# A hyperbolic attention loop in another order on all engines, with the first two squares of each step made by ScalarE

## The chip, the core and the metric

The program runs on one NeuronCore of a Trainium2 chip. The engines are TensorE (PE: matmuls, PEld: its weight loads), VectorE (DVE), ScalarE (ACT), GpSimd (POOL) and the queue engine SyncE (SP). They run side by side, each in the order of its own instruction list, and wait for one another through counting semaphores. The metric is the device time of the program in microseconds, the median of several runs. SBUF is the working memory, PSUM the memory that TensorE writes.

## The reference

The input is 16 sequences of 256 tokens with 128 features, 4096 tokens in all, in float32. Two blocks follow, each with a layer norm ahead of it, one behind it and a residual.

```
q, k, v, importance, alpha = projections of layernorm(x)      # 16 heads of 8
qn, kn = q, k at unit length, times a scale;  q_hyp, k_hyp = expmap0(qn), expmap0(kn)
mdot  = max(q0*k0 - sum(qi*ki), 1 + 1e-6)
dist  = arccosh(mdot);  scores_hyper = -dist*dist / softplus(log_k)
scores = (1-alpha) * (q.k)/sqrt(8) + alpha * scores_hyper,  causal
y = softmax(scores) * spike_mask @ v;  out = y @ Wout.T + bout
x = x + layernorm(out)
then: top-1 of 8 experts, gelu feed-forward, layernorm, residual, layernorm, residual
```

The distance is the costly part: for each of 16 heads and each pair of a query and a key, arccosh(m) is computed as a logarithm of a sum of two square roots, its square is multiplied by a factor of the head and the query (`acb`, alpha over the curvature), and the product of q and k is added.

## The kernel before

The 32 tiles of 128 tokens are taken in pairs: one pair is one sequence of 256 tokens and one batch `b` of 16 (`NB`). A batch's score matrix is cut into six chunks `c` of 128 x 1024 elements (`CHUNKS`): chunks 0 and 1 hold the first tile's queries, eight heads of 128 columns each; chunks 2 to 5 the second tile's, four heads of 256 columns each.

The attention is a software pipeline of steps `s` = 0 to 16 (`steps`). A full step (`has_prev`, `has_two`, `work`) works on three batches at once: it makes the distances of batch `s`, the scores of batch `b = s-1`, and the sums over the values of batch `a = s-2`. For a chunk the work is, in this order:

- `produce(..., "floor")` on PE: the hyperbolic products into one of two PSUM tiles `score[0]`, `score[1]`. `floor` (in DVE's list `low(c)`): DVE clips them into `zb[c]`.
- ACT takes two square roots of them (L1450 into `za`, L1453 in place). The two are added: `add_roots` of chunks 0 and 1 on POOL (L705), of chunks 2 to 5 on DVE (L1781). `log` on ACT (L1396) makes the distance.
- one step later `square` on DVE (L1763) makes `v*acb*v`, one instruction per head; `produce(..., "mix")` on PE makes the q.k products with the mask into a score tile; `score_of` (in DVE's list `top(c)`, L1774) adds the two and finds each head's row maximum.
- `split_max` on POOL (five small instructions, L691 to L701) cuts the maxima into three bfloat16 terms; `turn_max` on PE and `evac_max` on ACT turn them into rows. `turn` on PE subtracts them and transposes the scores into `tra`, `exps` on ACT takes the exponentials in two halves `j`, `attend` on PE multiplies them with the values, also in two halves. `untangle` (PE) and `normalise` (DVE, L1747 to L1753) end a batch.

Which product goes into which of the two score tiles is set by the list that `items` returns: entry `pos` goes to tile `pos % 2`, and its matmuls wait until DVE has read entry `pos - 2` (`prod(pos)`). `c` counts within a kind.

POOL also makes the operands of the hyperbolic and plain products (HYP and EUC) of the batch `s+1`: `vectors` (L623 to L632), `upper` (L648, four instructions) and `lower` (L655, four instructions in two pairs), which SP's transposing DMAs then bring into `opd`; and it copies `acb` (`factors`, L664) and the values (`values`, L671). In the kernel before, `upper` and the `lower` pairs wait for DVE's squares (`x_ok`) or its sums (`z_ok`), although these write nothing that they read.

ACT's step has two parts, as its square roots and its logarithms need different function tables: first the twelve square roots of the six chunks, then `evac_max`, `log` and `exps`. All orders are written out by hand in `step` of each engine.

## Time and profile before

| | |
|---|---|
| median of 3 runs | 849.44 us (848.62 to 854.9) |
| profiled execution | 850.94 us, its span 848.9 us |
| VectorE busy | 737.2 us, 87% of the span |
| TensorE (matmul) busy | 618.5 us, 73% |
| ScalarE busy | 592.4 us, 70% |
| GpSimd busy | 581.0 us, 68% |

Busy times are shares of the whole span, which holds a projection at the start, the attention steps, and the feed-forward at the end. A row of the trace gives a start and a length in us, the engine, the line, the operation, what is written and read, the shape and the count of merged instructions. Lengths of neighbours on one engine overlap by some 0.1 us; what an instruction costs in a row of many is the distance from its start to the start of the next.

### The profile page before, as it was taken

What the parts mean: (1) busy time and instruction counts of PE and PEld (TensorE: products, weight loads), DVE (VectorE), ACT (ScalarE), POOL (GpSimd) and SP (SyncE); (2) the same over time, 40 slices, a digit from 0 to 9 for tenths busy, and PEclk for the clock granted to TensorE, in tenths of its full rate; (3) what the DMA queues carried; (4) which work ended last, traced back from release to release, by engine and by line L of the source; (5) the groups of instructions that cost most, each with busy time, mean ns of one, the idle gap of its engine ahead of it and who ended that gap; (6) DMA issues with size and microseconds to landing.
All of it is one profiled execution on the core that took longest, in us unless ns stands there. A gap on an engine that the chain in (4) does not pass through costs nothing. (4 is left out here: it accounts for less than half of the span.)

```text
span 848.9 us, 16957 instructions
## 1 busy us (share of the span) xinstructions
PE 618.5 (73%) x5202; PEld 495.1 (58%) x5202; DVE 737.2 (87%) x2388; ACT 592.4 (70%) x905; POOL 581.0 (68%) x1101
## 2 busy tenths in 40 slices
PE   3771147878788788798897888969799863299960
PEld 1430026656576576576676766757578763299950
DVE  4769999988999999999999999999989876068982
ACT  3769738796978978879789788796855531057762
POOL 5497347868778787777787787875653577217775
PEclk9985559899999999999999999999899865599995
DMA  4022012112021121111321311113300013765610
GB/s 119 1 51 49 0 13 39 26 26 51 17 35 27 26 51 26 27 27 26 51 26 26 51 26 26 27 26 79 101 9 1 2 64 135 243 203 170 201 55 20
DMA packets 86951, 46.20 MB, mean 54 GB/s; under 512 B 69947, under 2 KB 78526, under 8 KB 86864
## 3 DMA queue, kind: packets, MB, share of 16 engines
q1 hardware_dynamic: 84080, 38.72, 20.7%
q0 software_dynamic: 2784, 6.43, 2.1%
q8 instruction: 41, 0.67, 0.3%
q14 instruction: 46, 0.38, 0.2%
HBM read 20.72 MB, written 8.10 MB: 34 GB/s over the span
## 5 line engine op out<-in xcount | busy, mean ns | idle before, releaser
L1763 DVE SCALAR_TENSOR_TENSOR za<-za,acb 128x256 f32<-128x256 f32 (+1 forms) x512 | 200.6, 455 | 1.9 <-POOL acb L664 1.9
L1774 DVE CUSTOM_DVE_ANT_0 za<-score,za 128x256 f32<-128x256 f32 (+1 forms) x512 | 148.1, 351 | 2.4 <-issue 0.7
L956 PE MATMUL score<-opd 32*128 32x256 f16 (+1 forms) x1024 | 79.7, 254 | 87.5 <-DVE zb L1741 76.8
L1037 PE MATMUL yps<-pt,vone 128*72 128x128 f32 x1024 | 136.5, 291 | 0.0
L1037 PEld LDWEIGHTS yps<-pt,vone 128*72 128x72 f32 x1024 | 123.7, 154 | 8.6 <-issue 4.2
L1741 DVE TENSOR_SCALAR zb<-score 128x1024 f32<-128x1024 f32 x96 | 113.5, 1213 | 13.3 <-PE score L956 13.2
L1015 PE MATMUL tra<-ident,za 128*128 128x128 f32 x768 | 121.0, 282 | 0.0
L956 PEld LDWEIGHTS score<-opd 32*128 32x128 f16 x1024 | 30.4, 94 | 131.1 <-DVE zb L1741 103.1
L1450 ACT ACTIVATE za<-zb 128x1024 f32<-128x1024 f32 x96 | 100.2, 1043 | 6.5 <-DVE zb L1741 6.4
L1453 ACT ACTIVATE zb<-zb 128x1024 f32<-128x1024 f32 x96 | 101.5, 1057 | 3.0
L1010 PE MATMUL tra<-mrow,pick 128*128 128x256 bf16 (+1 forms) x512 | 76.0, 253 | 36.1 <-ACT pt L1403 16.1
L1396 ACT ACTIVATE za<-za 128x1024 f32<-128x1024 f32 x96 | 101.5, 1062 | 0.0
L705 POOL TENSOR_TENSOR za<-za,zb 128x1024 f32<-128x1024 f32 x32 | 75.2, 2372 | 35.6 <-DVE za L1763 33.7
L1410 ACT ACTIVATE mrow<-yps 12x128 bf16<-12x128 bf16 (+1 forms) x96 | 25.8, 269 | 97.8 <-PE yps L995 97.1
L1015 PEld LDWEIGHTS tra<-ident,za 128*128 128x128 f32 x768 | 90.9, 146 | 1.6
L655 POOL TENSOR_TENSOR stk<-vec,stk 128x256 f16<-128x256 f32 x128 | 86.3, 696 | 1.9
L1781 DVE TENSOR_TENSOR za<-za,zb 128x1024 f32<-128x1024 f32 x64 | 78.5, 1230 | 0.0
L1403 ACT ACTIVATE pt<-tra 128x512 f32<-128x512 f32 x128 | 69.8, 597 | 4.3 <-PE tra L1015 2.9
L1010 PEld LDWEIGHTS tra<-mrow,pick 128*128 128x128 bf16 x512 | 43.4, 101 | 47.5 <-issue 38.7
L648 POOL TENSOR_SCALAR stk<-vec 128x256 f16<-128x256 f32 x128 | 49.8, 416 | 24.4 <-DVE za L1763 23.7
L698 POOL TENSOR_TENSOR mrest<-mrest,mterm 128x4 f32<-128x4 f32 (+1 forms) x96 | 52.6, 548 | 7.7
L691 POOL CAST mterm<-mxs 128x4 bf16<-128x4 f32 (+1 forms) x96 | 23.9, 249 | 42.2 <-DVE mxs L1774 20.4
(267 smaller groups left out, 1334.7 us busy)
## 6 DMA issues: line engine op xcount, KB each, us to landing
za<-in_w SPq DMA_DIRECT2D x39, 256.0 KB, 3.2
za<-rows_d SPq DMA_DIRECT2D x39, 132.0 KB, 2.3
rows_d<-vec SPq DMA_DIRECT2D x9, 132.0 KB
out_x<-zb,za POOLq DMA_INDIRECT x39, 2.5
xin<-in_x SPq DMA_DIRECT2D x1, 512.0 KB, 4.7
opd<-stk SPq DMA_TRANSPOSE x32, 4.3
rows_d<-big,zb POOLq DMA_INDIRECT x32, 2.4
big<-in_wo SPq DMA_DIRECT2D x1, 256.0 KB
```

What stands on the lines that cost most here:

```text
L655: last = nc.gpsimd.tensor_tensor(low, given, high, ALU.subtract)
L956: last = nc.tensor.matmul(bank2[:, col:col + width], opd[32 * r:32 * r + 32, par, kind, 0, tt, g, :], opd[32 * r:32 * r + 32, par, kind, 1 ...
L1010: nc.tensor.matmul(tra[j][:, n * width:(n + 1) * width].rearrange("p (t q) -> p t q", q=P), pick[nh][:, head:head + 1].broadcast_to([P, P] ...
L1015: last = nc.tensor.matmul(tra[j][:, n * P:(n + 1) * P], za[:, par, c, j * 512 + n * P:j * 512 + (n + 1) * P], ident[:, :], start=False, st ...
L1037: last = nc.tensor.matmul(yps[0:YW, col:col + P], vflat[:, par, t, first:first + YW], weights_of(b, k)[:, n, :], start=(k == 0 and n == 0) ...
L1396: nc.scalar.activation(za[:, par, c, :], za[:, par, c, :], ACT.Ln).then_inc(l_ok, 1)
L1450: nc.scalar.activation(za[:, par, c, :], zb[:, c, :], ACT.Sqrt, scale=0.5 / (HS * HS)).then_inc(s1_ok, 1)
L1453: nc.scalar.activation(zb[:, c, :], zb[:, c, :], ACT.Sqrt, bias=1.0, scale=0.5 / (HS * HS)).then_inc(s_ok, 1)
L1741: V.tensor_scalar(zb[:, c, :], bank2[:, :], M_MIN * HS * HS, -HS * HS, ALU.max, ALU.add).then_inc(w_ok, 1)
L1763: last = V.scalar_tensor_tensor(v, v, acb[:, par, tt * H + h:tt * H + h + 1], v, ALU.mult, ALU.mult)
L1774: last = V.tensor_tensor_reduce(out=v, in0=bank2[:, col:col + width], in1=v, scale=1.0, scalar=-3.0e38, op0=ALU.add, op1=ALU.max, accum_ou ...
L1781: V.tensor_tensor(za[:, par, c, :], za[:, par, c, :], zb[:, c, :], ALU.add).then_inc(z_ok, 1)
```

## The change

`square` of the chunks 0 and 1 is divided (`SQ = 2`): ACT squares the logarithm, and DVE multiplies the whole chunk by `acb` in one instruction instead of eight. The six chunks' `floor` and `mix` entries alternate in another order (`MIXED`: F0 F1 M0 F2 F3 M1 F4 F5 M2 M3 M4 M5, where all F came first), so which score tile an entry uses changes too. The lists of DVE, ACT, PE and POOL for a full step are written in another order; `turn` and `attend` can be issued in halves. On POOL all waits for `z_ok` and that for `x_ok` ahead of `upper` are gone; the one ahead of the first `add_roots` stays.

```diff
-                return [("floor", c) for c in range(NC_)] + [("mix", c) for c in range(NC_)]
+                kinds = [iter(range(NC_)), iter(range(NC_))]
+                return [(("floor", "mix")[k], next(kinds[k])) for k in MIXED]
...
 # POOL, step
                 if build:
-                    pool.wait_ge(x_ok, b * NC_ + 1)
                     upper(s + 1, HYP)
+                split_max(b, bpar, 0)
+                factors(s, par, False)
+                pool.wait_ge(x_ok, b * NC_ + 2)
+                add_roots(s, par, 0)
+                if build:
                     lower(s + 1, HYP, 0, 2)
-                if work:
-                    pool.wait_ge(x_ok, b * NC_ + 2)
-                    add_roots(s, par, 0)
-                    add_roots(s, par, 1)
-                split_max(b, bpar, 0)
+                add_roots(s, par, 1)
                 split_max(b, bpar, 1)
-                if build:
-                    pool.wait_ge(z_ok, s * ZV + 1)
-                    lower(s + 1, HYP, 2, 4)
                 split_max(b, bpar, 2)
                 if build:
-                    pool.wait_ge(z_ok, s * ZV + 2)
+                    lower(s + 1, HYP, 2, 4)
+                split_max(b, bpar, 3)
+                values(s, par, False)
+                split_max(b, bpar, 4)
+                split_max(b, bpar, 5)
+                if build:
                     upper(s + 1, EUC)
...
 # ACT
+            def square(s, par, c):
+                act.wait_ge(ln_ok, s * SQ + c + 1)
+                v = za[:, par, c, :]
+                nc.scalar.activation(v, v, ACT.Square).then_inc(q_ok, 1)
...
 # DVE, square of c < SQ, and step
+                    v = za[:, par, c, :].rearrange("p (r g w) -> p r g w", r=2, w=width)
+                    a = acb[:, par, tt * H:(tt + 1) * H].rearrange("p (g r) -> p r g", r=4)
+                    a = a[:, rows[0]:rows[0] + 2, quads[0]:quads[0] + n]
+                    V.tensor_tensor(v, v, a.unsqueeze(3).broadcast_to([P, 2, n, width]), ALU.mult).then_inc(x_ok, 1)
...
+ new order: square 0, low 0, low 1, square 1, top 0, low 2, low 3, top 1, low 4, square 2, low 5, top 2,
+            square 3, square 4, add 2, top 3, top 4, add 3, square 5, add 4, top 5, add 5, normalise
...
 # PE, step
                     if has_two:
-                        turn(a, par, 5)
                         attend(a, par, 2)
+                        turn(a, par, 5, (0,))
                     prod(4)
                     prod(5)
+                    prod(6)
+                    prod(7)
+                    turn_max(b, bpar, 0)
                     if has_two:
                         attend(a, par, 3)
-                    prod(6)
-                    prod(7)
+                        turn(a, par, 5, (1,))
+                    prod(8)
+                    prod(9)
+                    prod(10)
                     if has_two:
                         attend(a, par, 4)
-                    prod(8)
-                    turn_max(b, bpar, 0)
...
 # PE, turn_y (behind the last full step)
-                pe.wait_ge(y_ok, 2 * n + 2)
+                pe.wait_ge(y_ok, NB - 2 if n == 0 else 2 * n + 2)
```

The order on POOL around the step's start, in the kernel before. L671 is `values`, L648 `upper` (HYP), L655 the first pair of `lower`, L705 the two `add_roots`, L691 the head of the first `split_max`.

```order
L671 COPY vone<-big 128x16x8 [waits pv_ok]
L671 COPY vone<-big 128x16x8
L648 TENSOR_SCALAR stk<-vec 128x16x16 [waits opd_ok,tok_step,x_ok]
L648 TENSOR_SCALAR stk<-vec 128x32x8
L648 TENSOR_SCALAR stk<-vec 128x16x16
L648 TENSOR_SCALAR stk<-vec 128x32x8
L655 TENSOR_TENSOR stk<-vec,stk 128x16x16 [waits tok_step]
L655 TENSOR_TENSOR stk<-vec,stk 128x32x8
L705 TENSOR_TENSOR za<-za,zb 128x1024 [waits s_ok,x_ok]
L705 TENSOR_TENSOR za<-za,zb 128x1024 [waits s_ok]
L691 CAST mterm<-mxs 128x8 [waits sc_ok,mt_ps]
```

The same place in the changed kernel, where L654 is `upper`, L697 to L707 `split_max`, L670 `factors`, L711 `add_roots` and L661 `lower`:

```order
L654 TENSOR_SCALAR stk<-vec 128x16x16
L654 TENSOR_SCALAR stk<-vec 128x32x8
L697 CAST mterm<-mxs 128x8 [waits mt_ps,tok_step,sc_ok]
L699 TENSOR_TENSOR mrest<-mxs,mterm 128x8 [waits mt_step]
L702 CAST mterm<-mrest 128x8 [waits mt_step]
L704 TENSOR_TENSOR mrest<-mrest,mterm 128x8 [waits mt_step]
L707 CAST mterm<-mrest 128x8 [waits mt_step]
L670 COPY acb<-acf 128x32 [waits x_ok]
L711 TENSOR_TENSOR za<-za,zb 128x1024 [waits s_ok,x_ok]
L661 TENSOR_TENSOR stk<-vec,stk 128x16x16
L661 TENSOR_TENSOR stk<-vec,stk 128x32x8
L711 TENSOR_TENSOR za<-za,zb 128x1024 [waits s_ok]
```

The first `split_max` stands ahead of the two sums now, the sums are apart with a `lower` pair between them, and the work on EUC operands and `vectors` has moved from the middle of the step to its end, behind the last `split_max`:

```order
L707 CAST mterm<-mrest 128x4 [waits mt_step]
L654 TENSOR_SCALAR stk<-vec 128x16x16 [waits opd_ok,tok_step]
L654 TENSOR_SCALAR stk<-vec 128x32x8
L654 TENSOR_SCALAR stk<-vec 128x16x16
L654 TENSOR_SCALAR stk<-vec 128x32x8
L661 TENSOR_TENSOR stk<-vec,stk 128x16x16 [waits tok_step]
L661 TENSOR_TENSOR stk<-vec,stk 128x32x8
L661 TENSOR_TENSOR stk<-vec,stk 128x16x16
L661 TENSOR_TENSOR stk<-vec,stk 128x32x8
L629 TENSOR_TENSOR vec<-big 128x2x128 [waits toke_ok,tok_step]
L631 COPY vec<-big 128x2x128
```

Between the last `split_max` of one step and the first of the next POOL now has 18 instructions: four `upper`, four `lower`, six of `vectors` and four `upper`. Before these were 17, with the two long sums among them.

On PE, the place of the first `turn_max` (L994 reading `mterm`) in the changed kernel. L1036 is `attend(a, 3)`, L1009 and L1014 `turn(a, 5)`, second half, and the L955 with L963 behind them are `prod(8)`, the q.k products of chunk 2.

```order
L955 MATMUL score1<-opd 128x256 [waits sc_ok]
L955 MATMUL score1<-opd 128x256 x3
L994 MATMUL yps<-identb,mterm 24x128 [waits mr_ok,mt_ok]
L1036 MATMUL yps<-pt,vone 72x128 [waits exp_ok]
L1036 MATMUL yps<-pt,vone 72x128 x3
L1036 MATMUL yps<-pt,vone 72x128 [waits exp_ok]
L1036 MATMUL yps<-pt,vone 72x128 x3
L1009 MATMUL tra1<-mrow,pick4 128x256 [waits exp_ok,mr_ok,sc_ok]
L1009 MATMUL tra1<-mrow,pick4 128x256
L1014 MATMUL tra1<-ident,za 128x128 x4
L955 MATMUL score0<-opd 128x256 [waits w_ok]
L955 MATMUL score0<-opd 128x256 x3
```

Before, the products of chunk 2 stood ahead of the first `turn_max`, and nothing of `attend` or `turn` stood between it and the next product:

```order
L956 MATMUL score0<-opd 128x256 [waits sc_ok]
L956 MATMUL score0<-opd 128x256 x3
L964 MATMUL score0<-maskb,identb 128x2x128 x2
L995 MATMUL yps<-identb,mterm 24x128 [waits mr_ok,mt_ok]
L956 MATMUL score1<-opd 128x256 [waits sc_ok]
L956 MATMUL score1<-opd 128x256 x3
L964 MATMUL score1<-maskb,identb 128x2x128 x2
```

## Rows read from the trace of the kernel before

**Rows 1.** Busy time by engine in one step of the loop (us, then busy time and count).

```profile
core 0: us, PE busy (x) PEld busy (x) DVE busy (x) ACT busy (x) POOL busy (x), PEclk, DMA share, GB/s
348.50:382.70 34.20, 29.02 (x262) 22.96 (x262) 33.62 (x109) 28.87 (x40) 26.98 (x58) 0.95 0.17 32
```

**Rows 2.** Waits of DVE in the three steps from 348.5: us, times, longest.

```profile
DVE zb L1741 <- PE score L956: 1.4, 3, 0.5
```

**Rows 3.** Timeline of DVE in one step: start, length, line, operation.

```profile
349.65 3.01 DVE L1763 SCALAR_TENSOR_TENSOR za<-za,acb 128x128 f32<-128x128 f32 x8
352.59 2.34 DVE L1741 TENSOR_SCALAR zb<-score 128x1024 f32<-128x1024 f32 x2
354.85 2.59 DVE L1763 SCALAR_TENSOR_TENSOR za<-za,acb 128x128 f32<-128x128 f32 x8
357.37 2.34 DVE L1741 TENSOR_SCALAR zb<-score 128x1024 f32<-128x1024 f32 x2
...
363.14 1.67 DVE L1763 SCALAR_TENSOR_TENSOR za<-za,acb 128x256 f32<-128x256 f32 x4
364.72 1.22 DVE L1781 TENSOR_TENSOR za<-za,zb 128x1024 f32<-128x1024 f32 x1
365.86 0.42 DVE L1774 CUSTOM_DVE_ANT_0 za<-score,za 128x256 f32<-128x256 f32 x1
...
367.23 2.12 DVE L1763 SCALAR_TENSOR_TENSOR za<-za,acb 128x256 f32<-128x256 f32 x4
```

**Rows 4.** Timeline of ACT: two evacuations, one logarithm, the next row.

```profile
365.39 1.08 ACT L1403 ACTIVATE xin<-tra 128x512 f32<-128x512 f32 x2
366.36 1.06 ACT L1396 ACTIVATE za<-za 128x1024 f32<-128x1024 f32 x1
```

**Rows 5.** Timeline of POOL in the same step.

```profile
348.71 0.62 POOL L623 TENSOR_TENSOR vec<-big 128x256 f32<-128x256 f32 x1
...
351.30 0.70 POOL L671 COPY vone<-big 128x128 f32<-128x128 f32 x2
352.76 1.51 POOL L648 TENSOR_SCALAR stk<-vec 128x256 f16<-128x256 f32 x4 [0.76 <-DVE za L1763]
354.35 1.37 POOL L655 TENSOR_TENSOR stk<-vec,stk 128x256 f16<-128x256 f32 x2
357.52 4.68 POOL L705 TENSOR_TENSOR za<-za,zb 128x1024 f32<-128x1024 f32 x2 [1.80 <-DVE za L1763]
...
364.64 1.35 POOL L696 CAST mterm<-mrest 128x8 bf16<-128x8 f32 x1 [0.17 <-POOL mrest L693]
...
366.58 1.30 POOL L655 TENSOR_TENSOR stk<-vec,stk 128x256 f16<-128x256 f32 x2
...
381.35 0.19 POOL L691 CAST mterm<-mxs 128x4 bf16<-128x4 f32 x1 [0.91 <-POOL stk L655]
...
382.75 0.21 POOL L664 COPY acb<-acf 128x32 f32<-128x32 f32 x1
```

**Rows 6.** The squares in 367.1 to 369.3 alone: least, median and greatest ns.

```profile
L1763 DVE SCALAR_TENSOR_TENSOR za<-za,acb x4: 470/471/931, 367.2 to 368.9; 128x256 f32<-128x256 f32 x4
```

**Rows 7.** Timeline of PE in the same step.

```profile
372.00 1.97 PE L1037 MATMUL yps<-pt,vone 128*72 128x128 f32 x16
373.80 0.38 PE L1010 MATMUL tra<-mrow,pick 128*128 128x256 bf16 x2
...
374.46 0.38 PE L1010 MATMUL tra<-mrow,pick 128*128 128x256 bf16 x2
...
375.21 0.39 PE L956 MATMUL score<-opd 32*128 32x256 f16 x4
...
375.86 0.22 PE L995 MATMUL yps<-identb,mterm 128*12 128x128 bf16 x1
```

**Rows 8.** Timeline of PE: another `attend` of the same step.

```profile
360.55 3.54 PE L1037 MATMUL yps<-pt,vone 128*72 128x128 f32 x16
```

**Rows 9.** Busy time by engine ahead of and in that stretch (columns as in Rows 1).

```profile
357.10:360.50 3.40, 1.86 (x22) 0.84 (x21) 3.35 (x11) 3.37 (x4) 2.98 (x2) 1.00 0.00 0
360.50:364.00 3.50, 3.50 (x17) 3.15 (x15) 3.50 (x29) 3.42 (x5) 3.00 (x7) 0.52 0.01 2
```

More of the change, by code:

```diff
@@ L57, in sandwich @@
     ZV = NC_ - ZP
+    SQ = 2
     YW = H // 2 * (D + 1)
@@ L1003, in turn @@
                 pe.wait_ge(mr_ok, b * NC_ + c + 1)
-                for j in range(2):
+                for j in halves:
                     k = 2 * c + j
@@ L1026, in attend @@
                     pe.wait_ge(v_ok, 2 * b + 2)
-                for j in range(2):
+                for j in halves:
                     k = 2 * c + j
@@ L1142, in step @@
+                    turn(b, bpar, 0, (1,))
+                    turn_max(b, bpar, 2)
+                    turn(b, bpar, 1, (0,))
+                    if has_two:
+                        attend(a, par, 5, (1,))
+                    turn(b, bpar, 1, (1,))
+                    turn(b, bpar, 2, (0,))
+                    prod(11)
+                    produce(s + 1, 1 - par, build, True, 0, free=(s, users[-2]))
+                    turn_max(b, bpar, 3)
+                    turn(b, bpar, 2, (1,))
                     if has_two:
@@ L1143, in step @@
                         untangle(a)
-                    turn_max(b, bpar, 2)
                     attend(b, bpar, 0)
-                    turn(b, bpar, 2)
-                    prod(11)
-                    turn_max(b, bpar, 3)
-                    attend(b, bpar, 1)
-                    turn(b, bpar, 3)
-                    produce(s + 1, 1 - par, build, True, 0, free=(s, users[-2]))
-                    turn_max(b, bpar, 4)
+                    turn(b, bpar, 3, (0,))
+                    turn_max(b, bpar, 4)
@@ L1153, in step @@
+                    turn(b, bpar, 3, (1,))
+                    produce(s + 1, 1 - par, build, True, 1, free=(s, users[-1]))
+                    attend(b, bpar, 1, (0,))
+                    turn_max(b, bpar, 5)
+                    attend(b, bpar, 1, (1,))
                     turn(b, bpar, 4)
-                    produce(s + 1, 1 - par, build, True, 1, free=(s, users[-1]))
-                    turn_max(b, bpar, 5)
                     return
@@ L1395, in log, with exps @@
                     act.wait_ge(z_ok, s * ZV + c - ZP + 1)
-                nc.scalar.activation(za[:, par, c, :], za[:, par, c, :], ACT.Ln).then_inc(l_ok, 1)
-            def exps(b, c):
-                for j in range(2):
+                v = za[:, par, c, :]
+                nc.scalar.activation(v, v, ACT.Ln).then_inc(ln_ok if c < SQ else l_ok, 1)
+            def square(s, par, c):
+                act.wait_ge(ln_ok, s * SQ + c + 1)
+                v = za[:, par, c, :]
+                nc.scalar.activation(v, v, ACT.Square).then_inc(q_ok, 1)
+            def exps(b, c, halves=(0, 1)):
+                for j in halves:
                     k = 2 * c + j
@@ L1500, in step @@
                     evac_max(s - 1, 0)
-                if has_two:
-                    exps(s - 2, 5)
-                for c in range(NC_):
-                    log(s, par, c)
-                    if has_two and c == 1:
-                        feature_y(s - 2)
-                    if has_prev and c < 4:
-                        evac_max(s - 1, c + 1)
-                    if has_prev and c < 5:
-                        exps(s - 1, c)
-                if has_prev:
-                    evac_max(s - 1, 5)
+                    if has_two:
+                        exps(s - 2, 5)
+                    evac_max(s - 1, 1)
+                    log(s, par, 0)
+                    exps(s - 1, 0, (0,))
+                    square(s, par, 0)
+                    evac_max(s - 1, 2)
+                    exps(s - 1, 0, (1,))
+                    exps(s - 1, 1, (0,))
+                    log(s, par, 1)
+                    exps(s - 1, 1, (1,))
+                    if has_two:
+                        feature_y(s - 2)
+                    log(s, par, 2)
+                    exps(s - 1, 2, (0,))
+                    evac_max(s - 1, 3)
+                    log(s, par, 3)
+                    exps(s - 1, 2, (1,))
+                    log(s, par, 4)
+                    evac_max(s - 1, 4)
+                    exps(s - 1, 3)
+                    log(s, par, 5)
+                    evac_max(s - 1, 5)
+                    square(s, par, 1)
+                    exps(s - 1, 4)
+                else:
+                    for c in range(NC_):
+                        log(s, par, c)
+                        if c < SQ:
+                            square(s, par, c)
             steps(act, step)
@@ L1996, in step @@
                         factors_tail(2)
[L1997 to L2000 removed]
                     top(2)
                     square(b, bpar, 3)
+                    square(b, bpar, 4)
+                    add_roots(s, par, 2)
+                    top(3)
+                    top(4)
                     add_roots(s, par, 3)
[L2004 to L2005 removed]
+                    square(b, bpar, 5)
                     add_roots(s, par, 4)
[L2007 to L2008 removed]
+                    top(5)
                     add_roots(s, par, 5)
```

52 lines of the change are left out of this document (21 added, 31 removed).

## The prediction, as it was put on record before the changed kernel ran

> **What bounds the kernel now.** I read the busy times of one step first, then VectorE's waits, then the timelines of the four engines over the same step. A full step takes 34.2 us, and VectorE (DVE) is busy for 33.6 of them [rows 1]; in three steps it waits 1.4 us in all, each time for a score product [rows 2]. ScalarE (ACT) is busy 28.9 us, the matmuls 29.0, GpSimd (POOL) 27.0 [rows 1]. So the loop goes at DVE's pace, and all else hangs on it. The program has 15 steps of this kind (1 to 15); what a step gains or loses counts 15 times.
>
> **Part 1: the divided squares.** DVE now spends 2.94 and 2.52 us on the squares of chunks 0 and 1 (349.65 to 352.59, 354.85 to 357.37) [rows 3]. In their place come two TENSOR_TENSOR of 128x1024. No row has one with a broadcast factor; the sum of two SBUF operands of that size takes 1.14 us from start to start (364.72 to 365.86) [rows 3]. That is the lower bound, today's 2.5 the upper one; I take 1.14, since the shape is the same and only the stride of one input differs. DVE's step falls by 5.46 - 2.28 = 3.2 us to 30.4. In this are 0.5 us that one group of the other squares lost (below), so 29.9 us without any collision. ACT gets two Squares at the price of a logarithm, 0.97 us from start to start (the step from 365.39 to 366.36 is the pair of evacuations, the logarithm's own length is 1.06) [rows 4]: 28.9 + 1.9 to 2.1 = 30.8 to 31.0 us. The order of the instructions shows no further table load. If nothing else held the loop it would go at 31 us.
>
> **Part 2: the chain through POOL and PE.** The new order closes a loop that the old one did not have. I count from E, the end of DVE's `top(5)`, which is the last maximum of a step.
>
> - POOL starts the last `split_max` 0.2 us later. It costs 1.4 us (381.35 to 382.75) [rows 5]. Its first and its last instruction now meet a two-operand DVE instruction of 1.2 us (add 5, then square 0), and such a meeting holds POOL up: a CAST of 0.2 us took 1.35 beside the sum at 364.72 [rows 3, 5]. I put 0.9 us for each: 3.4 us after E.
> - `upper` 1.6 us (352.76 to 354.35), two `lower` pairs of 1.3, held up once by square 1 (0.7), `vectors` 2.6 (348.71 to 351.30), `upper` again 1.6, the first `split_max` 1.4, small waits between them 0.4 [rows 5]: together 10.9. The first split ends 14.4 us after E, though its maxima (`top(0)`) lie there from about 8.5 on.
> - PE waits for it at the first `turn_max`. Behind this stand `attend(a, 3)`, 1.80 us, half a `turn`, 0.66, and only then the product that `top(2)` reads, 0.7 [rows 7]. With 0.4 us for the semaphores and `turn_max`: 3.6 us. So `top(2)` can start 18.0 us after E.
> - From `top(2)` to the next E, DVE has four tops of 1.37 (365.86 to 367.23), three squares of 1.58 (363.14 to 364.72), three sums of 1.14 [rows 3]: 13.6 us.
>
> That loop is 31.6 us long. DVE's own work between E and `top(2)` is only 29.9 - 13.6 = 16.3, so it would idle 1.7 us there.
>
> **Part 3: who meets whom at the memory.** Row 6 shows four squares of the same size, three of 470 ns and one of 931: the slow one starts at 367.2 while POOL's two-operand `lower` pair (366.58 to 367.88) is under way [rows 5, 6]. A DVE instruction with two SBUF operands waits for a two-operand POOL instruction to end, and afterwards they alternate. DVE's clipping and its tops, which read PSUM, are not touched: POOL's two sums run beside them at 4.68 us for both [rows 3, 5]. In the new order `add_roots(0)` follows the first split: it starts at E + 14.6 and holds for 2.3 us (half of 4.68). Square 2 of DVE would by its own work start at 16.3 - 1.15 (low 5) - 1.58 = E + 13.5; two stalls ahead of it (PE is still at `turn(a, 4)` when `low(0)` sets the first product free, and `attend(a, 2)` stands ahead of the product for `low(3)`) I estimate at 0.6, from attend's 1.8 and turn's 0.66 twice [rows 7]. So it runs from 14.1, one or two of its four instructions get through, the rest wait until 16.9 and then alternate with a `lower` pair of 1.3 us: done at 18.7, `low(5)` at 19.9. `top(2)` thus starts 1.9 us later than the chain through PE alone would let it. The second sum then falls beside `low(5)` and `top(2)` and costs nothing. Squares 3 to 5 and the sums meet splits and the other `lower` pair: between 0 and 2.3 us, I take 1.2, from the one loss of 0.46 in row 6 for some three meetings. The sum is 31.6 + 1.9 + 1.2 = 34.7 us a step, 0.5 over today's 34.2. The 1.9 is the upper bound of what the first meeting costs; the lower one is the 0.46 of row 6, with which a step would be 33.3 us and the program 834. I take the upper one, since the sum on POOL is one instruction 3.5 times as long as the `lower` that made the 0.46.
>
> "The shared pair is an exclusive lock, not a bandwidth split", says the Trainium skill (SBUF — State Buffer, section "SBUF: two separate sides"): whichever starts first has it for the whole instruction and the other one blocks. The trace agrees where it can be seen (931 ns against 470); no row shows a sum of POOL in the way of a square. By the rule the step would be the 34.7 us, by the 0.46 us of the row the 33.3.
>
> **Edits that cost nothing.** POOL now has the operands of HYP ready some 24 us after E, and PE wants them transposed for the next step's first product at about 30; between nothing and 2 us of waiting on PE there, which reaches DVE only if it is longer than the tops that lie between, so I count nothing. ACT's row of `evac_max(1)`, the logarithms and exponentials has some 3 us of slack if a step takes 34.7; if the loop were faster, ACT would bind at 31. The new wait of `turn_y(0)` comes once, beside other work: at most 1 us. The last batch's two squares fall on DVE in the drain: 3.2 us less, of which I count half, as that stretch waits for several engines.
>
> **The sum.** 15 x 0.5 = +7.5, ends -1.5: +6 us. The profiled execution took 850.94 us (span 848.9), 1.5 above the median of 849.44. On the median that is 855.4, so 855 us. A measurement here tells about 1% (8.5 us) from no change.
>
> **Rivals.**
>
> 1. *The collisions mostly miss.* Square 2 is through before the sum on POOL starts, and the second sum meets `top(2)`. For it: the distance is 0.5 to 1 us only, and the two stalls ahead of square 2 are my estimate. Against it: with square 2 out of the way, `top(2)` starts at 18.0 and square 3 at 19.4, in the middle of the second sum (18.2 to 20.6). A step of 31.6 + 1.0 = 32.6 us gives 15 x -1.6 - 1.5 = -25.5, so 824 us. Chance 0.32, between 812 and 840.
> 2. *The PE clock falls on the chain (slower).* PE has little to do between `low(2)`'s product and the wait for the first split. Ahead of 360.5 the matmuls were busy 1.86 of 3.4 us, and then the granted clock was 0.52, which is the level of 1.2 GHz, and `attend` took 3.54 us where 1.97 is usual [rows 7 to 9]. Today this hides behind DVE. In the new order `attend(a, 3)`, `turn` and the product would be 3.16 us at full clock and some 5.7 at half: `top(2)` at E + 20.5 instead of 19.9, and PE late again for square and top behind it, as `turn_max(1)` stands behind two more products. It decides when a PE chain at half speed is longer than DVE's blocked squares, and it then gives 35.5 us or more, 15 x 1.3 - 1.5 = +18, so 867 and up. Chance 0.14.
> 3. *ACT alone binds.* POOL's chain is shorter than I add up, and no two-operand instructions meet: 31 us a step, 15 x -3.2 - 1.5 = -49.5, so 800 us. It needs 0.6 us less on the loop and no collision at all. Chance 0.04.
> 4. The forecast itself: the 3.2 us that DVE is spared return as idle time ahead of `top(2)` and as squares that wait. Chance 0.50, 843 to 866: the range comes from 0 to 2.3 us for the meetings of part 3 (34.0 to 35.3 a step).
>
> **How the numbers follow.** Faster by over 1% (under 841): rival 1 but for its edge, 0.29, and rival 3, 0.04: 0.33. Slower by over 1% (over 858): rival 2, 0.14, and the upper part of the forecast's range, 0.19: 0.33. Within: 0.31 of the forecast and 0.03 of rival 1: 0.34. Both signs hold much, so the forecast's own range is 843 to 866, and the one that should hold the time 8 times in 10 is 822 to 872; left out are rival 3, the faster quarter of rival 1 and half of rival 2.
>
> **What would show it.** DVE's busy time per step near 31 to 32 us with 2 to 3 us idle, ended by PE's product ahead of `top(2)`; the group of squares with lengths up to 2.5 us; POOL's first `split_max` starting more than 5 us after its `top(0)`; the broadcast product at 1.2 us; ACT with idle time ahead of its `evac_max`. I would be wrong if DVE's idle time per step is below 1 us (rival 1), if the squares stay under 0.5 us beside POOL's sums (no lock), or if the product with the broadcast factor takes 2 us.

## The result and the profile after

The changed kernel took 871.41 us (870.57 to 874.36, 4 runs) where the kernel before took 850.78 beside it: a ratio of 1.0243 [1.0194, 1.0292], so 2.4% slower. The profiled execution's span is 868.9 us. The time lies inside the stated range of 822 to 872, but at its very edge. It is 16 us above the forecast of 855, outside the forecast's own range of 843 to 866, and among the times that rival 2 named (867 and up).

Page of the changed kernel, busy time by engine and two groups (line, operation, count, busy us, mean ns of one, idle before and its main releaser):

```profile
PE 638.7 (74%) x5202; PEld 508.2 (58%) x5202; DVE 729.7 (84%) x2164; ACT 633.0 (73%) x937; POOL 601.0 (69%) x1101
...
L1813 DVE CUSTOM_DVE_ANT_0 za<-score,za 128x256 f32<-128x256 f32 (+1 forms) x512 | 148.1, 350 | 24.4 <-PE score L963 21.7
...
L1802 DVE SCALAR_TENSOR_TENSOR za<-za,acb 128x256 f32<-128x256 f32 x256 | 151.9, 657 | 0.0
...
L1797 DVE TENSOR_TENSOR za<-za,acb 128x1024 f32<-128x1024 f32 x32 | 40.2, 1256 | 12.6 <-ACT za L1409 12.6
```

VectorE is busy for 729.7 us, 7.5 less than before, although the division should have spared it 3.2 a step, 48 in all. The four undivided squares of a step (L1802, 16 instructions) run at 657 ns each, where one alone takes 470 [rows 6]. VectorE also idles: 24.4 us ahead of its tops and 12.6 ahead of the new broadcast product. Busy time by engine in three neighbouring steps of the changed kernel:

```profile
494.00:527.60 33.60, 27.45 (x243) 21.19 (x241) 32.16 (x97) 30.49 (x41) 29.36 (x58) 0.92 0.17 32
527.60:564.70 37.10, 33.44 (x274) 26.78 (x273) 33.91 (x96) 30.93 (x41) 27.91 (x58) 0.84 0.17 30
564.70:601.60 36.90, 30.32 (x274) 23.29 (x272) 35.86 (x96) 32.27 (x43) 28.03 (x58) 0.91 0.16 30
```

The steps are not alike. From 207 us on, the distance from one `normalise` to the next goes 33.6, 37.2, 36.9, 35.7 us and then the same again, for eleven steps; the mean of the twelve steps before the last is 36.0, against 34.6 in the kernel before (34.3 once its loop has settled). So a step costs 1.3 us more on the mean, 20 us over 15 steps, for the 20.6 us of the medians. In these steps, the last included (38.9 us long, 34.1 before), the means split so: the six squares took VectorE 12.15 us a step before and 12.17 now (two products 2.44, four groups 9.73), and its idle time rose from 1.1 to 2.6 (without the last step from 1.0 to 2.1). All means of squares and idle time below are of these thirteen steps. **The whole saving of the division came back as squares that wait, and idle time came on top.**

The 33.6 us step is the one that the prediction walks through. VectorE in it, from the last `top(5)` on (start, length, line, operation):

```profile
492.48 0.41 DVE L1813 CUSTOM_DVE_ANT_0 za<-score,za 128x256 f32<-128x256 f32 x1
...
494.91 1.22 DVE L1797 TENSOR_TENSOR za<-za,acb 128x1024 f32<-128x1024 f32 x1
496.04 2.35 DVE L1772 TENSOR_SCALAR zb<-score 128x1024 f32<-128x1024 f32 x2
...
501.53 1.22 DVE L1772 TENSOR_SCALAR zb<-score 128x1024 f32<-128x1024 f32 x1
...
506.87 3.77 DVE L1802 SCALAR_TENSOR_TENSOR za<-za,acb 128x256 f32<-128x256 f32 x4
510.56 1.21 DVE L1772 TENSOR_SCALAR zb<-score 128x1024 f32<-128x1024 f32 x1
512.67 0.42 DVE L1813 CUSTOM_DVE_ANT_0 za<-score,za 128x256 f32<-128x256 f32 x1 [0.90 <-PE score L963]
```

And POOL beside it:

```profile
505.82 0.19 POOL L697 CAST mterm<-mxs 128x8 bf16<-128x8 f32 x1 [0.19 <-DVE mxs L1813]
...
507.10 0.29 POOL L707 CAST mterm<-mrest 128x8 bf16<-128x8 f32 x1 [0.17 <-POOL mrest L704]
...
507.77 2.58 POOL L711 TENSOR_TENSOR za<-za,zb 128x1024 f32<-128x1024 f32 x1
510.31 1.48 POOL L661 TENSOR_TENSOR stk<-vec,stk 128x256 f16<-128x256 f32 x2
511.76 2.36 POOL L711 TENSOR_TENSOR za<-za,zb 128x1024 f32<-128x1024 f32 x1
```

E is 492.9. `top(0)` is done at 501.5, E + 8.6 (8.5 was said); the first split ends at 507.4, E + 14.5 (14.4); the first sum starts at E + 14.9 (14.6) in the middle of square 2, which begins at 506.87 (E + 14.0, said 14.1). Three squares get through, the fourth waits: 3.77 us for the group. `top(2)` starts at E + 19.8 (19.9).

That last mark agrees by luck. The walk had `top(2)` wait for the blocked squares (19.9) and had PE's chain done at 18.0. In the trace the squares and `low(5)` are done earlier, at 511.8 (E + 18.9), and VectorE then waits 0.90 us for PE's product. PE from the first `turn_max` on:

```profile
507.45 0.23 PE L994 MATMUL yps<-identb,mterm 128*24 128x128 bf16 x1 [1.18 <-POOL mterm L707]
507.61 2.87 PE L1036 MATMUL yps<-pt,vone 128*72 128x128 f32 x16
510.27 0.63 PE L1009 MATMUL tra<-mrow,pick 128*128 128x256 bf16 x2
510.70 1.06 PE L1014 MATMUL tra<-ident,za 128*128 128x128 f32 x4
```

From the end of the split to the start of `top(2)` it is 5.3 us where 3.6 were said: `attend(a, 3)` takes 2.66 us from start to start for 1.80, half a `turn` 1.42 for 0.66. The granted clock over 507.6 to 512.5 is 0.65; in the 3.4 us ahead of the split's end the matmuls were busy for 0.79. So in the one step that the prediction walks through, the slow PE chain of rival 2 ended last, and not the squares.

What the walk did not hold is the next step. PE at the end of this one:

```profile
524.85 0.41 PE L955 MATMUL score<-opd 32*128 32x128 f16 x8 [1.89 <-DMA opd<-stk]
...
526.89 2.93 PE L1036 MATMUL yps<-pt,vone 128*72 128x128 f32 x16
```

PE waits 1.89 us for the operands of HYP. From 170 to 640 us (time, how often, longest) it does so in four steps, among them each of the 33.6 us steps:

```profile
PE score L955 <- DMA opd<-stk: 7.0, 4, 1.9
```

The chain of waits through it (start, length, what):

```profile
519.48 0.65 POOL stk L661
...
520.47 4.24 DMA opd<-stk
524.71 0.14 issue
524.85 0.41 PE score L955 x8
```

POOL's second `lower` pair of HYP now stands behind the second sum and two splits; the transposing DMA adds 4.24 us. Behind this wait the granted clock is 0.66 over 5 us and an `attend` takes 2.93 us (1.97 at full clock, rows 7), and then VectorE waits three times in a row for `low(1)`, square 1 and `top(0)`, 0.94 + 1.46 + 0.56 us.

The squares of chunk 2 in the two following steps (least, median, greatest ns):

```profile
L1802 DVE SCALAR_TENSOR_TENSOR za<-za,acb x4: 473/900/2584, 543.3 to 547.5; 128x256 f32<-128x256 f32 x4
L1802 DVE SCALAR_TENSOR_TENSOR za<-za,acb x4: 886/1520/2560, 578.6 to 582.3; 128x256 f32<-128x256 f32 x4
```

The groups take 4.6 and 6.2 us instead of the 1.7 of four squares alone. In the first they meet a `lower` pair and the second sum (from 544.7). In the second POOL's first sum has begun 0.5 us ahead of them and its second one at 582.1, so that every one of the four waits for something.

### The profile page after: what moved, and what is told of

Same layout as the page of the kernel before. It is cut to its first block, busy times and chain, and to the rows that moved or that the text cites. A ratio compares the mean times of both kernels' runs of the same rounds, so it can differ in the third digit from the quotient of the medians.

```text
span 868.9 us, 16838 instructions
## 1 busy us (share of the span) xinstructions
PE 638.7 (74%) x5202; PEld 508.2 (58%) x5202; DVE 729.7 (84%) x2164; ACT 633.0 (73%) x937; POOL 601.0 (69%) x1101
## 4 chain that ended last, share of the span: by engine, by line
PE 33%; DVE 29%; POOL 15%; issue 11%; DMA 3%; ACT 2%; POOLq 0%; SPq 0%; DVEq 0%; ACTq 0%
PE yps L1036 13%; DVE za L1802 10%; DVE za L1813 7%; PE tra L1014 6%; POOL out_x L887 4%; DVE zb L1772 3%; POOL rows_d L776 3%; PE tra L1009 3%; PE score L955 3%; DMA opd<-stk 3%; POOL zb L782 2%; PE score L963 2%; POOL stk L661 2%; DVE za L1820 2%; PE score L1270 1%
## 5 line engine op out<-in xcount | busy, mean ns | idle before, releaser
L1813 DVE CUSTOM_DVE_ANT_0 za<-score,za 128x256 f32<-128x256 f32 (+1 forms) x512 | 148.1, 350 | 24.4 <-PE score L963 21.7
L955 PE MATMUL score<-opd 32*128 32x128 f16 (+1 forms) x1024 | 81.5, 260 | 110.4 <-DVE zb L1772 59.7
L1036 PE MATMUL yps<-pt,vone 128*72 128x128 f32 x1024 | 155.1, 313 | 0.0
L1802 DVE SCALAR_TENSOR_TENSOR za<-za,acb 128x256 f32<-128x256 f32 x256 | 151.9, 657 | 0.0
L1036 PEld LDWEIGHTS yps<-pt,vone 128*72 128x72 f32 x1024 | 138.9, 169 | 4.4
L955 PEld LDWEIGHTS score<-opd 32*128 32x128 f16 x1024 | 30.7, 95 | 163.4 <-DVE zb L1772 77.2
L1014 PE MATMUL tra<-ident,za 128*128 128x128 f32 x768 | 123.8, 287 | 0.0
L661 POOL TENSOR_TENSOR stk<-vec,stk 128x256 f16<-128x256 f32 x128 | 102.1, 823 | 1.5
L697 POOL CAST mterm<-mxs 128x4 bf16<-128x4 f32 (+1 forms) x96 | 37.3, 388 | 86.2 <-DVE mxs L1813 58.8
L1014 PEld LDWEIGHTS tra<-ident,za 128*128 128x128 f32 x768 | 93.6, 149 | 2.0
L711 POOL TENSOR_TENSOR za<-za,zb 128x1024 f32<-128x1024 f32 x32 | 77.9, 2438 | 7.4 <-ACT zb L1466 7.4
L1416 ACT ACTIVATE pt<-tra 128x512 f32<-128x512 f32 x128 | 73.2, 596 | 8.6 <-PE tra L1014 6.1
L1009 PE MATMUL tra<-mrow,pick 128*128 128x256 bf16 (+1 forms) x512 | 78.4, 258 | 1.1 <-ACT xin L1416 0.4
L707 POOL CAST mterm<-mrest 128x4 bf16<-128x4 f32 (+1 forms) x96 | 42.7, 445 | 16.1 <-POOL mrest L704 16.1
L887 POOL DMA_INDIRECT out_x<-zb,za x39 | 43.0, 1102 | 13.8 <-issue 11.0
L1797 DVE TENSOR_TENSOR za<-za,acb 128x1024 f32<-128x1024 f32 x32 | 40.2, 1256 | 12.6 <-ACT za L1409 12.6
```

The costliest lines, as they stand in the source:

```text
L661: last = nc.gpsimd.tensor_tensor(low, given, high, ALU.subtract)
L955: last = nc.tensor.matmul(bank2[:, col:col + width], opd[32 * r:32 * r + 32, par, kind, 0, tt, g, :], opd[32 * r:32 * r + 32, par, kind, 1 ...
L1009: nc.tensor.matmul(tra[j][:, n * width:(n + 1) * width].rearrange("p (t q) -> p t q", q=P), pick[nh][:, head:head + 1].broadcast_to([P, P] ...
L1014: last = nc.tensor.matmul(tra[j][:, n * P:(n + 1) * P], za[:, par, c, j * 512 + n * P:j * 512 + (n + 1) * P], ident[:, :], start=False, st ...
L1036: last = nc.tensor.matmul(yps[0:YW, col:col + P], vflat[:, par, t, first:first + YW], weights_of(b, k)[:, n, :], start=(k == 0 and n == 0) ...
L1802: last = V.scalar_tensor_tensor(v, v, acb[:, par, tt * H + h:tt * H + h + 1], v, ALU.mult, ALU.mult)
```

## The experiments

Each ratio is to runs of the kernel before on the same chip; `+` and `-` are against the changed kernel unless another base is named. The experiments ran on several chips, where the kernel before had medians of 849 to 855 us, so a difference in us between kernels of two chips is good to a few us only.

### The division alone, in the old order

```diff
 # base: the kernel before
+    SQ = 2        # and the divided square of DVE, ACT's square(s, par, c) behind exps(s - 1, c) for c < 2
```

> The kernel before with the divided squares alone: ScalarE squares chunks 0 and 1 behind their logarithms, VectorE multiplies each with acb in one instruction; all orders, waits and score tiles as before. Theory 'collisions' (the changed kernel loses its gain because GpSimd's long sums meet VectorE's squares): here the sums still start behind the squares of chunks 0 and 1, so VectorE keeps the 3.2 us per step, a step takes 31.5 to 32.5 us, the program 810 to 825 us. Rival 'the division itself costs' (ScalarE at 31 us a step with its waits, or the broadcast product, binds): 845 us or more.

868.96 us, 1.0181 [1.0107, 1.0254]. The theory misses by over 40 us, and the rival's time, 845 or more, holds: with all orders as they were, VectorE is busy for 2.5 us less a step (33.5 to 31.0), ScalarE makes two squares more, and the kernel is slower. A step is 36.2 us. VectorE's waits in three steps:

```profile
DVE zb L1752 <- PE score L959: 11.8, 6, 2.1
DVE za L1793 <- PE score L967: 2.9, 5, 0.9
```

So something other than VectorE goes at 34 us a step in the old order, and the reading on which the prediction starts ("the loop goes at DVE's pace") is at most half true. ACT shows it. In the kernel before, from one load of the square roots' table to the next:

```profile
384.36 1.28 ACT L1450 ACT_TABLE_LOAD   x1
...
398.00 1.28 ACT L1455 ACT_TABLE_LOAD   x1
...
399.58 1.09 ACT L1403 ACTIVATE xin<-tra 128x512 f32<-128x512 f32 x2
...
418.57 1.28 ACT L1450 ACT_TABLE_LOAD   x1
```

The same in the old order with the division:

```profile
393.68 1.28 ACT L1459 ACT_TABLE_LOAD   x1
407.32 1.28 ACT L1464 ACT_TABLE_LOAD   x1
...
408.91 1.09 ACT L1412 ACTIVATE xin<-tra 128x512 f32<-128x512 f32 x2
...
429.27 1.28 ACT L1459 ACT_TABLE_LOAD   x1
```

The twelve roots take 13.64 us in both. Only then come the last exponentials of a batch, only with them is PE's next `turn` free, PE then works through a list of some 15 us (`turn`, `attend`, `turn_max`, products), and its last transposes release ACT's last exponentials, ahead of the next roots. Every engine repeats once in a step, so the length alone says nothing; what counts is that there is next to no wait in it. In the kernel before the roots follow one another without a gap, PE waits 0.51 us ahead of `turn` and then runs without a wait from 400.33 to 414.0. So this loop is full at 34.2 us, as VectorE's is, and takes 35.6 with the division. The difference lies behind the second table load: 20.6 us before, 22.0 now. PE there, first in the kernel before and then with the division:

```profile
400.33 0.38 PE L1010 MATMUL tra<-mrow,pick 128*128 128x128 bf16 x4 [0.51 <-ACT xin L1403]
...
401.75 0.23 PE L995 MATMUL yps<-identb,mterm 128*24 128x128 bf16 x1
```

```profile
409.65 0.58 PE L1013 MATMUL tra<-mrow,pick 128*128 128x128 bf16 x4 [4.14 <-ACT xin L1412]
...
412.29 0.23 PE L998 MATMUL yps<-identb,mterm 128*24 128x128 bf16 x1
```

As VectorE frees the score tiles earlier, PE is done with its products at 405.5 and stands still for 4.14 us, and the two halves of `turn` behind that take 2.64 us instead of 1.42; the granted clock over them is 0.52, the level of 1.2 GHz, against 1.00. That accounts for 1.2 of the 1.4 us. It is read from one step of each trace; no run kept PE busy in that gap, so that the clock is the cause of the whole loss (1.8%, 15 to 18 us) is not shown.

### The two squares of ScalarE elsewhere, in the old order

```diff
 # base: the division alone
-                    if c < SQ:
-                        square(s, par, c)          # behind exps(s - 1, c)
+                    if c in (2, 3):
+                        square(s, par, c - 2)      # ahead of evac_max(s - 1, c + 1)
```

> The kernel before with the divided squares alone, and ScalarE's two squares placed where it waits in the profile of before (ahead of evac_max 3 and 4) instead of right behind exps 0 and 1. Theory 'ScalarE's place': the 18 us that the division cost in the old order are its two squares standing ahead of rows that PE waits for; here they fill gaps, and a step goes to 32.5 to 34 us: 825 to 845 us. Rival 'ScalarE's sum of work in the chain with PE and VectorE': 860 us or more wherever the squares stand.

867.63 us, 1.0182 [1.0121, 1.0243]: nothing changes. The rival's time holds, but not its reason, ScalarE's sum of work: the chain of waits from 394 to 432 us, in this kernel as in the one before it, goes through the roots, the exponentials and PE's list, and neither of the two squares is in it.

### The order alone, squares undivided

```diff
-    SQ = 2
+    SQ = 0                    # and the two square(...) of ACT left out
```

> The changed kernel with undivided squares (eight instructions on VectorE for chunks 0 and 1, none on ScalarE). Theory 'collisions': the new order costs by itself; two groups of 2.1 to 2.9 us instead of 1.2 each add 2 to 3 us of VectorE work per step, of which its idle time ahead of the tops takes up to 1: 895 to 910 us. Rival 'PE and its clock set the step' (VectorE has idle time that hides the squares): under 885 us.

899.63 us, 1.0542 [1.0466, 1.0617]. Page of this kernel:

```profile
L1800 DVE SCALAR_TENSOR_TENSOR za<-za,acb 128x256 f32<-128x256 f32 (+1 forms) x512 | 253.8, 562 | 0.0
```

The squares are 253.8 us, 53 more than the 200.6 of the same 512 instructions before, 3.5 us for each of 15 steps, and VectorE is idle for 0.9 us a step only. **The new order by itself costs 5.4%, and squares that meet POOL's work account for all of it.** In it the division is worth 28 us (899.6 to 871.4; 25 by the two ratios); in the old order it costs 15 to 18.

### POOL's first sum behind square 2

```diff
-                pool.wait_ge(x_ok, b * NC_ + 2)
+                pool.wait_ge(x_ok, b * NC_ + 3)
                 add_roots(s, par, 0)
```

> The changed kernel with one number changed: GpSimd's first sum waits for square 2 (x_ok b*6+3 instead of b*6+2). Theory 'collisions': the group of square 2 falls from 3.8 to 6.3 us to about 1.7, the sums start 1 to 2 us later and the second one meets squares 3 and 4 instead, so 1 to 2 us of some 3 are won per step: 845 to 858 us. Rival 'PE and its clock': the time ahead of top(2) stays, only as idle time: 866 to 875 us.

878.28 us, 1.0318 [1.0236, 1.0400]: above the change by 0.7%, though the two intervals overlap, and outside both expectations. The squares fell from 9.73 to 7.83 us a step, as meant, but VectorE's idle time rose from 2.6 to 4.7. In three steps:

```profile
POOL za L711 <- DVE za L1802: 11.6, 3, 4.7
```

POOL now waits 3.9 us a step for square 2, and the `lower` pairs, splits and DMAs behind it come that much later. PE waits for the operands of HYP, from 170 to 640 us:

```profile
PE score L955 <- DMA opd<-stk: 26.1, 12, 2.8
```

In the changed kernel that was 7.0 us in four. A meeting that is avoided by waiting costs at least as much here as the meeting.

### The product of chunk 2 ahead of the first `turn_max`

```diff
                     prod(7)
+                    prod(8)
                     turn_max(b, bpar, 0)
                     ...
                         turn(a, par, 5, (1,))
-                    prod(8)
```

> The changed kernel with the product of chunk 2 (prod 8) issued ahead of the first turn_max, so that it no longer stands behind attend(a,3) and half a turn. Rival 'PE chain': the idle time ahead of top(2), 0.9 to 2.1 us in two steps of four, goes, and the step with it: 855 to 862 us. Theory 'collisions': top(2) comes earlier and square 3 then meets the second sum on GpSimd, which it now just misses: 866 to 873 us.

864.81 us, 1.0138 [1.0052, 1.0223], 6.6 us less than the change (9 by the ratios, whose intervals overlap). VectorE's idle time falls by 0.7 us a step, and the squares rise by 0.15. The number lies between the two expectations, and the trace speaks for the PE chain: little of the idle time came back as meetings.

### PE kept busy

```diff
+                    for _ in range(3 if prev and c >= 4 else 0):
+                        products(score[pos % 2], par, HYP, c, False)
                     products(score[pos % 2], par, HYP, c, False).then_inc(m_ps, 1)
```

> The changed kernel, with the products of floors 4 and 5 issued four times each (same operands, same result), which keeps TensorE busy for some 2 us of the 3 us in which it waits ahead of the first split. Theory 'clock': the granted clock no longer falls on attend(a,3), the long steps (37 us) come near the short one (33.6 us), the program goes to 845 to 860 us. Theory 'chain' (PE is late because it does everything one behind the other, at any clock): the three more products delay the tops by 0 to 0.5 us a step: 871 to 880 us.

867.22 us, 1.0157 [1.0079, 1.0234]: between the two expectations, and not told apart from the change, as the intervals overlap. The added products lengthen PE's list and lift its clock at once (mean granted clock 0.856 against 0.848), so this run does not tell the clock's share.

### The two sums back on VectorE

```diff
-    ZP = 2
+    ZP = 0                    # add_roots(0) and (1) leave POOL
                     square(b, bpar, 2)
+                    add_roots(s, par, 0)
                     low(5)
+                    add_roots(s, par, 1)
```

> The changed kernel with the sums of chunks 0 and 1 made by VectorE (2.3 us more on it per step) and none by GpSimd (4.7 us less). Theory 'collisions': VectorE's four groups of squares fall from 9.7 to under 7.2 us per step, and GpSimd's chain from the last maxima to the second split is 2.4 us shorter: 850 to 865 us. Rival 'chain through PE': VectorE's time goes up by 2.3 us in a step it bounds: 875 us or more.

857.02 us, 1.0072 [1.0041, 1.0103], 14 us less than the change, though VectorE does two sums more (2.5 us a step). The 16 squares fall from 9.73 to 7.54 us a step, 2.2 us, which alone would not pay for the sums. The rest is idle time, down from 2.6 to 1.1: POOL's list is shorter by the sums, and PE's waits for the operands of HYP fall from 7.0 us in all to 0.7. This run does not part the meetings from the shorter list.

### The operands of HYP early

```diff
                 add_roots(s, par, 0)
                 if build:
-                    lower(s + 1, HYP, 0, 2)
+                    lower(s + 1, HYP, 0, 4)
                 add_roots(s, par, 1)
                 ...
-                if build:
-                    lower(s + 1, HYP, 2, 4)
```

> The changed kernel with all four lower of HYP ahead of the second sum, so that the transposing DMAs land 5 to 6 us earlier. Theory 'operands late': PE's wait for the next batch's first product (up to 1.9 us, on the chain in every second or third step) goes, and what stands behind it in PE's list comes earlier: 855 to 866 us. Rival: the second sum, the splits and ScalarE's logarithms come 1.3 us later and cost as much: 869 to 878 us.

855.61 us, 1.0068 [1.0037, 1.0099]. Two instructions of 0.65 us, moved ahead of one sum, give back 16 us (15 by the ratios), as much as taking both sums off POOL. The wait for the DMA is gone, and so is the pattern of four: each step from 169 to 588 us is 34.9 us. The waits themselves were 7.0 us. Of the 1.1 us that a step became shorter (the twelve steps before the last), 0.5 are squares that wait less, 0.3 idle time of VectorE, and the rest its sums and products. The edit also puts the second sum one `lower` pair later, and no run parts that from the earlier operands. What is left is VectorE's wait ahead of `top(2)`; PE there:

```profile
391.98 0.28 PE L992 MATMUL yps<-identb,mterm 128*24 128x128 bf16 x1 [0.96 <-POOL mterm L707]
392.19 3.69 PE L1034 MATMUL yps<-pt,vone 128*72 128x128 f32 x16
...
397.09 0.39 PE L953 MATMUL score<-opd 32*128 32x256 f16 x4
```

and the busy times around (columns as in rows 1):

```profile
388.20:392.10 3.90, 1.20 (x10) 0.34 (x9) 3.90 (x20) 3.84 (x5) 3.12 (x12) 0.77 0.49 89
392.10:395.90 3.80, 3.80 (x19) 3.59 (x19) 3.80 (x4) 3.38 (x4) 3.80 (x4) 0.50 0.00 0
```

This is rival 2: the matmuls are busy 1.20 of 3.90 us, then `attend(a, 3)` runs at the level of 1.2 GHz for 3.69 us, and `top(2)` comes 1.7 us late. It is there in the next steps too, in one degree or another (2.96 us at 427.0, 3.63 at 461.9).

### HYP early, and what is left

Four more kernels on that base: with `prod(8)` ahead of the first `turn_max`; with the first split earlier; and each of them with chunk 1's sum on VectorE.

```diff
 # hyp_split0: POOL, end of the step
+                if work and s < NB - 1:
+                    split_max(s, par, 0)        # and no longer at the start of step s + 1
                 vectors(s + 2)
 # sum1: ZP = 1, POOL's add_roots(s, par, 1) left out; DVE
+                    add_roots(s, par, 1)
                     top(2)
```

**HYP and `prod(8)`**

> Both single edits together: the four lower instructions of HYP ahead of the second sum, and prod(8) ahead of the first turn_max. With the first alone the step is 34.9 us and the program 855.6; VectorE still waits 1.7 us ahead of top(2), because attend(a, 3) took 3.69 us at the lower clock level with a turn behind it, both ahead of the product. Theory 'the PE chain ahead of top(2) is the rest of it': 1.0 to 1.7 us a step less, 832 to 843, and VectorE's wait ahead of top(2) gone. Rival 'the time comes back as meetings': top(2) earlier puts squares 3 and 4 into POOL's second sum, the gain is 0 to 0.5 us a step, 848 to 857, with the group of squares 3 and 4 longer than its 3.8 us. If the two edits' gains simply add (-15.8 and -6.6), 849.

857.58 us, 1.0053 [1.0033, 1.0073]. The wait ahead of `top(2)` is gone (0.5 us idle in each of two steps read), and nothing is won: the step is 34.7 instead of 34.9. The squares of chunks 3 and 4 in this kernel, and then with HYP early alone:

```profile
L1800 DVE SCALAR_TENSOR_TENSOR za<-za,acb x8: 471/471/2572, 400.2 to 405.1; 128x256 f32<-128x256 f32 x8
```

```profile
L1800 DVE SCALAR_TENSOR_TENSOR za<-za,acb x8: 473/474/987, 399.4 to 402.6; 128x256 f32<-128x256 f32 x8
```

`top(2)` is earlier, square 3 starts 0.1 us ahead of POOL's second sum at 400.32, and one of its squares waits for all of it. The rival holds: idle time turned into a meeting, one for one.

**HYP and the earlier first split**

> The HYP edit, and POOL's first split_max moved ahead of vectors and upper, to the end of the step's list, where its maxima are just ready. Theory 'POOL's chain sets top(2)': turn_max(0) can go 1.0 us earlier (it then waits for nothing but the product ahead of it), attend(a, 3) with it, VectorE's wait ahead of top(2) falls from 1.7 to 0.7 us: 840 to 846. Rival 'PE's list behind the split, not the split': attend(a, 3) starts earlier, but top(2) gains under 0.3 us, or the sums move and meet the squares longer: 851 to 860.

859.85 us, 1.0093 [1.0057, 1.0128]. The same again: where the step is shortest (34.9) the idle time is down to 0.5 us and the 16 squares are up to 10.8; the mean step is 35.3.

**HYP, `prod(8)`, and chunk 1's sum on VectorE**

> As the kernel with HYP and prod(8), and the sum of chunk 1 made by VectorE ahead of top(2) instead of by POOL. It costs VectorE 1.15 us a step and takes away POOL's second sum, 2.4 us, so nothing long is left for squares 3 and 4 to meet. Theory 'meetings hold the rest': squares 3 and 4 fall from 3.8 to 3.2 us or below and the step is 33.3 to 34.2 us, 832 to 845. Rival 'VectorE is the bound now': its list is 1.15 us longer and nothing comes back, 0.5 to 1.1 us a step over the kernel without this edit.

845.48 us (843.78 to 850.66, 12 runs), 0.9930 [0.9905, 0.9956]: 26 us below the change and 0.7% below the kernel before, a small gain but clear of the noise. It is the theory's case, half a us above its 832 to 845. Three of its steps:

```profile
374.20:408.00 33.80, 30.01 (x261) 23.20 (x261) 33.28 (x98) 31.04 (x42) 28.04 (x57) 0.90 0.17 32
408.00:442.90 34.90, 30.92 (x270) 23.86 (x269) 34.31 (x98) 32.09 (x42) 26.21 (x57) 0.90 0.16 32
442.90:476.60 33.70, 29.67 (x260) 22.76 (x257) 33.16 (x97) 30.77 (x42) 27.89 (x57) 0.90 0.17 33
```

With the second sum off POOL, squares 3 and 4 are back at 3.25 us and the earlier product is worth something. VectorE works 1.15 us a step more for the sum and gets 1.7 us back in the 16 squares (10.3 to 8.6).

**HYP, the earlier split, and chunk 1's sum on VectorE**

> The HYP edit, the earlier first split_max, and the sum of chunk 1 on VectorE ahead of top(2), with prod(8) in its old place. The sum fills part of VectorE's wait ahead of top(2). Theory 'meetings and the wait are the same 1 to 2 us': 838 to 850, VectorE's idle under 1 us a step. Rival 'VectorE is the bound': 852 to 865.

857.61 us, 1.0054 [1.0029, 1.0078]. The rival's time, but not its reason: VectorE idles 1.4 to 1.7 us a step, here mostly for ACT's Square ahead of a broadcast product (4.1 us in four steps). Taking the second sum off POOL is worth 2 us here and 12 together with `prod(8)`.

## Why the prediction came out as it did

- **Part 1, the price of the division: right.** The broadcast product takes 1.22 us, 1.13 from start to start (494.91 to 496.04). ACT's step is 30.5 to 32.3 us busy for the 30.8 to 31.0 said, and its instructions rose by the 32 squares alone (905 to 937), so there is no further table load.
- **"The loop goes at DVE's pace": half right.** The loop of ACT's roots, its exponentials and PE's list was just as full. The division alone shows it (1.8% slower where 25 to 40 us less was expected). A busy share of 98% on one engine is no proof that the others have slack; the reading that I left out was the stretch from one table load to the next, with the waits in it.
- **Part 2, the chain through POOL and PE: right as far as POOL goes,** within 0.4 us up to the end of the first split and the start of the first sum. PE's part was too short: 5.3 us for 3.6, as `attend(a, 3)` took 2.66 us from start to start in that step (3.34 in the next) for 1.80 and half a `turn` 1.42 for 0.66. So PE's chain set `top(2)` at E + 19.8, where the prediction had the squares set it at 19.9; two errors of about 1 us met in one number.
- **Part 3, the meetings: mechanism right, size somewhat over.** The lock is what the runs show: one square of 470 ns takes 2,560 to 2,584 when a sum of POOL has begun. "The shared pair is an exclusive lock" (Trainium skill, SBUF — State Buffer, section "SBUF: two separate sides") agrees with these numbers. The 1.9 in the sum is what square 2 loses beyond the idle time that it replaces; the walk itself holds 3.0 us of waiting for square 2 (14.1 to 18.7, less 1.58) and 1.2 for the others, 4.2 a step. The squares lost 9.73 - 6.3 = 3.4, where 6.3 is four groups at 1.58. "The second sum then falls beside `low(5)` and `top(2)` and costs nothing" holds in the 33.6 us step; in the two behind it the second sum met square 2.
- **Two slips in the working.** The meetings from 0 to 2.3 us give 33.5 to 35.8 us a step by the prediction's own terms (31.6 + 1.9), not 34.0 to 35.3; the measured 36.0 is above both. And a square that waits counts as busy, so the walk implies some 34 us busy and 0.6 idle, not the "31 to 32 us with 2 to 3 us idle" that stands under its signs; measured were 33.6 and 2.6.
- **"Edits that cost nothing": the step that failed.** I put the late operands of HYP at "between nothing and 2 us of waiting on PE" and then counted nothing, because tops of VectorE lie between. PE waited up to 1.9 us in four of thirteen steps, its granted clock was 0.66 behind the one shown, and the two steps that followed were 37.2 and 36.9 us. With these two instructions moved, the step is 34.9 us for the 34.7 of the sum, and the kernel 855.6 for the 855. The 0 should have been a term of about 1 us a step, and the sum 870. That the kernel without the late operands meets the forecast is in part luck too: it waits 1.7 us ahead of `top(2)` for a PE chain at the lower clock level, which the sum did not hold, and its squares lose 3.0 us where the walk had 4.2.
- **Rival 2 (the clock on the chain, 867 and up): its time came, its reason in part.** A slow `attend` ahead of `top(2)` came as described, in the walked step and many others. But it is there in the kernel of 855.6 us as well, so it is not what parts 855 from 871; and with `prod(8)` out from behind it on that base, the time did not fall, since the squares took it up.
- **Rival 1 (the collisions miss)** is refuted by the squares' mean of 657 ns. **Rival 3** never came near.

What stays open: whether the full clock behind PE's 4.1 us wait would undo the loss of the division alone, why the steps repeat in fours, and how 7.0 us of waits for the operands become 16 us. The clock's share in the changed kernel was not isolated.

## What to carry to other kernels

On an engine pair that locks the memory, idle time and meetings are one account: the guard turned meetings into idle time; with HYP early, `prod(8)` and the earlier split turned idle time into meetings, and none of the three made the kernel faster; taking the partner away (the second sum off POOL) together with the earlier product did. Before costing an edit at nothing, follow what it delays up to its DMA and to the wait behind that: two instructions of 0.65 us moved behind a sum cost 16 us. And look for a second full loop before one engine is named the bound: follow the others through one step, from a once-a-step event to the next, and see whether anything in between waits.

## What the runs showed of the hardware

- A group of four squares (1.7 us alone) took 3.8 us when it began 0.9 us ahead of POOL's first sum, and 6.2 us when it began 0.5 us behind it. In the latter, from 578.6, the squares alternate with POOL's first sum, the two instructions of a `lower` pair and the second sum: each waits for one of them, with a median of 1,520 ns.
- A transposing DMA of the operands took 4.24 us from issue to landing on PE's path.
- With the squares divided and all orders kept, PE's wait ahead of `turn` in the steps read grew from 0.51 to 4.14 us, and the granted clock of the matmuls behind it was 0.52 for 1.00: sparing one engine went with a slower list on another.
